# Attention and soft mixture of experts in one layer: the slots loaded transposed, their norm moved onto the logits, lambda and V moved ahead

**Trace summary.** How to read it: one execution, slowest core, us unless ns; L and a number is a source line. 1 busy time by engine, 2 the same in 40 slices (tenths; PEclk the granted TensorE clock), 3 DMA queues, 4 the chain that set the end, 5 groups by cost and what they waited for, 6 DMA issues and landing times.

```text
span 239.5 us, 4517 instructions; the slowest of 8 cores (237.1 to 239.5 us)
## 1 busy us (share of the span) xinstructions
PE 222.1 (93%) x1606; PEld 183.1 (76%) x1606; DVE 187.0 (78%) x373; ACT 154.9 (65%) x440; POOL 106.7 (45%) x150
## 2 busy tenths in 40 slices
PE   7985899999999999999899799989999999999980
PEld 2653787668777777876779677769999999999970
DVE  0785878959997969888515787949779999999864
ACT  0347687869999979977740179835654997975000
POOL 9700264445446997899870550000000096590013
PEclk9999589999999999999999999999999999999997
DMA  7922597791369993000899400000399993000002
GB/s 210 280 83 86 124 183 121 188 174 30 88 155 160 214 410 130 0 0 4 252 313 330 159 3 0 1 0 3 90 297 302 304 308 107 0 3 0 0 3 89
DMA packets 9286, 31.15 MB, mean 130 GB/s; under 512 B 1456, under 2 KB 2480, under 8 KB 6960
## 3 DMA queue, kind: packets, MB, share of 16 engines
q1 hardware_dynamic: 8976, 29.68, 45.5%
q10 hardware_dynamic: 288, 1.18, 1.5%
HBM read 27.19 MB, written 3.67 MB: 129 GB/s over the span
## 4 chain that ended last, share of the span: by engine, by line
PE 63%; DVE 22%; ACT 6%; POOL 4%; issue 3%; POOLq 0%; DVEq 0%
PE psum L605 12%; PE psum L579 7%; PE psum L530 5%; DVE w_lo L1219 5%; PE psum L746 5%; PE psum L628 4%; ACT prob L843 4%; PE psum L511 3%; PE psum L589 3%; PE psum L664 3%; DVE h_hi L1211 3%; POOL prob L948 2%; DVE h_lo L1212 2%; DVE logits L1242 2%; PE psum L730 2%
## 5 line engine op out<-in xcount | busy, mean ns | idle before, releaser
L843 ACT ACTIVATE prob<-psum,neg_max 128x512 f32<-128x512 f32 (+3 forms) x128 | 66.6, 549 | 9.6 <-DVE neg_max L1103 6.9
L1103 DVE TENSOR_REDUCE neg_max<-psum 128x1 f32<-128x384 f32 (+1 forms) x96 | 44.1, 501 | 2.8 <-PE psum L589 1.6
L605 PE MATMUL psum<-ident,prob 128*128 128x128 f32 x320 | 42.7, 274 | 0.7 <-POOL prob L948 0.7
L948 POOL TENSOR_SCALAR prob<-prob,lam_sum,inv_sum 128x128 f32<-128x128 f32 (+1 forms) x64 | 38.8, 620 | 7.3 <-DVE inv_sum L1113 6.4
L579 PE MATMUL psum<-k_stack,q_stack 128*128 128x512 f32 (+3 forms) x128 | 39.8, 387 | 2.2 <-ACT prob L843 2.2
L605 PEld LDWEIGHTS psum<-ident,prob 128*128 128x128 f32 x320 | 35.8, 141 | 4.3 <-issue 2.8
L746 PE MATMUL psum<-slots_t,w 128*128 128x128 f32 x256 | 30.0, 275 | 0.9 <-ACT slots_t L886 0.9
L746 PEld LDWEIGHTS psum<-slots_t,w 128*128 128x128 f32 x256 | 29.3, 192 | 1.2 <-issue 1.1
L579 PEld LDWEIGHTS psum<-k_stack,q_stack 128*128 128x128 f32 x128 | 22.2, 199 | 9.6 <-ACT prob L843 5.0
L843 ACT ACTIVATION_READ_ACCUMULATOR prob<-psum,neg_max 128x1 f32 x128 | 29.1, 227 | 0.0
L589 PE MATMUL psum<-mask_b,ident_b 128*128 128x256 bf16 (+1 forms) x80 | 21.5, 269 | 0.0
(11 more groups left out here) (158 smaller groups left out, 481.2 us busy)
## 6 DMA issues: line engine op xcount, KB each, us to landing
w<-in_w SPq DMA_DIRECT2D x16, 1024.0 KB, 9.6
qk_scr<-stage SPq DMA_DIRECT2D x12, 256.0 KB
q_stack<-qk_scr SPq DMA_DIRECT2D x6, 256.0 KB, 5.6
k_stack<-qk_scr SPq DMA_DIRECT2D x6, 256.0 KB, 6.7
slot_raw<-in_slot ACTq DMA_DIRECT2D x1, 1024.0 KB, 7.4
b_sb<-in_b SPq DMA_DIRECT2D x1, 1024.0 KB, 10.9
first<-in_first SPq DMA_DIRECT2D x1, 784.0 KB, 5.4
w_qk<-in_w_qk SPq DMA_DIRECT2D x1, 768.0 KB, 7.7
```

Source lines behind the costliest of these rows:

```text
L605: last = mm(t_bank(n)[:, col + P * (qt - j):col + P * (qt - j) + P], prob[a % P_SLOTS][:, branch, P_COL[qt] + P * j:P_COL[qt] + P * j + P] ...
L843: last = ac(prob[a % P_SLOTS][:, branch, P_COL[qt]:P_COL[qt] + KEYS[qt]], s_bank(n)[:, col:col + KEYS[qt]], ACT.Exp, scale=-1.0, bias=neg_ ...
L948: last = g.tensor_scalar(p2, p2, lam_sum1[:, a, qt:qt + 1], inv_sum2[:, a, qt:qt + 1], ALU.mult, ALU.mult)
L1103: last = v.tensor_reduce(neg_max[:, a, branch, qt:qt + 1], s_bank(n)[:, col:col + KEYS[qt]], AX.X, ALU.min)
```

**Timings so far.**

| | us |
|---|---|
| median of 3 runs | 241.73 (241.13 to 242.03) |
| the profiled execution | 241.51 |
| its span, slowest core (of 237.1 to 239.5) | 239.5 |
| TensorE busy | 222.1 (93%) |
| VectorE busy | 187.0 (78%) |
| ScalarE busy | 154.9 (65%) |
| GpSimd busy | 106.7 (45%) |

**Computes.**

```python
lam = exp(sum(lq1 * lk1)) - exp(sum(lq2 * lk2)) + 0.8              # one value for each head
attn = softmax(causal(Q1 @ K1.T) / 4) - lam * softmax(causal(Q2 @ K2.T) / 4)
O = attn @ V;  O = O / sqrt(mean(O * O) + 1e-5) * rms_scale * 0.2
x = layernorm(x + O @ Wo.T)

rmsnorm = lambda x, gamma: x / max(norm(x), 1e-12) * sqrt(256) * gamma
xn = rmsnorm(x, norm_gamma);  sn = rmsnorm(slot_embeds, slot_norm_gamma)
logits = einsum("bnd,esd->bnes", xn, sn)
dispatch = softmax(logits, over n);  combine = softmax(logits, over e and s)
slots = einsum("bnd,bnes->besd", xn, dispatch)
eo = gelu(slots @ w1 + b1) @ w2 + b2
x = layernorm(x + einsum("bmd,bnm->bnd", eo, combine))
```

**Modification.**

- The slots also come transposed from DRAM (`slot_t`), straight into `sn_t`. The 16 transposes on TensorE (SN), their evictions on ScalarE (SE) and the multiplications by norm and gamma on VectorE (NS) go. Gamma is applied where x transposed leaves PSUM; the slots' inverse norm becomes the scale of the exp and of the copy of the logits, and the negated maximum gets a small multiplication of its own.
- x is put into PSUM by ScalarE (WR) instead of by a matmul with the identity, and the output projection adds to it.
- Lambda's steps (LD, LA, LP, LR) stand in the opening, between 8 and 6 warm-up matmuls (FI) in place of the 20. `lam_in` is loaded from ScalarE's queue. The replicated selector `sel` is filled by ScalarE (RP) instead of VectorE.
- The four V steps move from units 15.0 to 21.1 to units 1.7 to 8.8, with banks of their own. The second Q and K group from unit 4 goes to 13, and the other numbers of the tables shift a little.
- The loads after the first wait for it; `w_qk` comes in two parts, and `w_v` before the second.

```diff
-N_WARM = 20
+N_WARM = (8, 6)
...
-HEAD_STEPS = (("CR", 0, 6.5), ("CD", 0, 6.9), ("T", 0, 10.6), ("T", 1, 11.2), ("TE", 0, 11.6), ("T", 2, 12.2),
-              ("TE", 1, 14.2), ("TE", 2, 14.7))
-GROUP_STEPS = (("PW", 0, 31.1), ("PV", 0, 32.5), ("PV", 1, 38.4), ("PV", 3, 40.6), ("PV", 2, 43.5), ("OC", 0, 47.6),
-               ("OS", 0, 49.4), ("MS", 0, 50.3), ("MR", 0, 52.4), ("RW", 0, 55.8), ("RT", 0, 56.6), ("RX", 0, 59.5))
-QK_STEPS = (("QH", 7.1), ("Q0", 0), ("Q1", 1.2), ("QL", 9.7), ("Q2", 3.6), ("QK", 5.5))
-QK_FROM = {(2, 0): 4, (2, 1): 7, (3, 0): 22, (3, 1): 26}
-OPENING = (("Q0", 0, 0), ("Q1", 0, 0), ("Q0", 0, 1), ("Q2", 0, 0), ("QK", 0, 0), ("Q1", 0, 1), ("Q2", 0, 1),
-           ("QH", 0, 0), ("QK", 0, 1), ("SH", 0, 0), ("QH", 0, 1), ("QL", 0, 0), ("QL", 0, 1), ("SH", 0, 1),
-           ("SV", 0, 0), ("Q0", 1, 0), ("MB", 0, 0), ("SV", 0, 1), ("SV", 1, 1), ("SV", 2, 1), ("Q1", 1, 0),
-           ("SV", 3, 1), ("Q2", 1, 0), ("SV", 1, 0), ("QK", 1, 0))
-EARLY_STEPS = (("QH", 1, 0, 0.1), ("QL", 1, 0, 1.2), ("Q0", 1, 1, 0.3), ("Q1", 1, 1, 0.7), ("SV", 2, 0, 2.1),
-               ("Q2", 1, 1, 1.4), ("QK", 1, 1, 2.4), ("QH", 1, 1, 3.2), ("SV", 3, 0, 4.9), ("QL", 1, 1, 4.2),
-               ("LD", 0, 0, 2.2), ("LA", 0, 0, 3.6), ("LP", 0, 0, 3.2), ("LR", 0, 0, 6.2), ("V", 0, 0, 15.0),
-               ("VE", 0, 0, 17.2), ("V", 1, 0, 18.3), ("VE", 1, 0, 21.5), ("V", 2, 0, 20.5), ("VE", 2, 0, 21.5),
-               ("V", 3, 0, 21.1), ("VE", 3, 0, 23.1), ("SS", 0, 0, 14.9), ("SS", 1, 0, 20.1), ("SS", 2, 0, 21.6),
-               ("SS", 3, 0, 22.5), ("NS", 0, 0, 23.2), ("NS", 1, 0, 25.9), ("NS", 2, 0, 29.4), ("NS", 3, 0, 33.7),
-               ("SN", 0, 0, 36.1), ("SE", 0, 0, 37.1), ("SN", 0, 1, 38.3), ("SE", 0, 1, 39.1), ("SN", 1, 0, 40.1),
-               ("SE", 1, 0, 41.1), ("SN", 1, 1, 41.8), ("SE", 1, 1, 43.4))
-LATE_PV = (("PW", 0, 69.9), ("PV", 0, 72.2), ("PV", 1, 72.8), ("PV", 3, 75.2), ("PV", 2, 75.5))
+HEAD_STEPS = (("CR", 0, 6.7), ("CD", 0, 7.3), ("T", 0, 10.2), ("T", 1, 11.8), ("TE", 0, 11.6), ("T", 2, 12.0),
+              ("TE", 1, 14.1), ("TE", 2, 14.9))
+GROUP_STEPS = (("PW", 0, 32.4), ("PV", 0, 32.5), ("PV", 1, 38.6), ("PV", 3, 41.9), ("PV", 2, 43.1), ("OC", 0, 46.8),
+               ("OS", 0, 47.4), ("MS", 0, 49.8), ("MR", 0, 53.7), ("RW", 0, 57.2), ("RT", 0, 56.9), ("RX", 0, 59.5))
+QK_STEPS = (("QH", 7.7), ("Q0", 0.5), ("Q1", 1.6), ("QL", 9.4), ("Q2", 3.5), ("QK", 5.6))
+QK_FROM = {(2, 0): 13, (2, 1): 17, (3, 0): 22, (3, 1): 28}
+OPENING = (("FI", 0, 0), ("LP", 0, 0), ("LD", 0, 0), ("LA", 0, 0), ("FI", 1, 0), ("RP", 0, 0),
+           ("Q0", 0, 0), ("Q1", 0, 0), ("LR", 0, 0), ("Q0", 0, 1), ("Q1", 0, 1), ("Q2", 0, 0), ("QK", 0, 0), ("Q2", 0, 1),
+           ("QK", 0, 1), ("QH", 0, 0), ("SH", 0, 0), ("QL", 0, 0), ("QH", 0, 1), ("SH", 0, 1), ("QL", 0, 1),
+           ("Q0", 1, 0), ("Q1", 1, 0), ("SV", 0, 0), ("MB", 0, 0), ("SV", 0, 1), ("SV", 1, 0), ("Q2", 1, 0),
+           ("SV", 1, 1), ("SV", 2, 1), ("QK", 1, 0), ("SV", 3, 1))
+EARLY_STEPS = (("QH", 1, 0, 0.7), ("QL", 1, 0, 2.2), ("Q0", 1, 1, 0.1), ("Q1", 1, 1, 0.7), ("SV", 2, 0, 3.5),
+               ("Q2", 1, 1, 1.1), ("QK", 1, 1, 1.5), ("QH", 1, 1, 2.2), ("SV", 3, 0, 5.5), ("QL", 1, 1, 5.8),
+               ("V", 0, 0, 1.7), ("VE", 0, 0, 4.2), ("V", 1, 0, 4.4), ("VE", 1, 0, 6.5), ("V", 2, 0, 6.5),
+               ("VE", 2, 0, 7.5), ("V", 3, 0, 8.8), ("VE", 3, 0, 10.6), ("SS", 0, 0, 21.8), ("SS", 1, 0, 23.1),
+               ("SS", 2, 0, 25.0), ("SS", 3, 0, 25.4), ("NS", 0, 0, 27.0))
+LATE_PV = (("PW", 0, 68.4), ("PV", 0, 70.4), ("PV", 1, 70.9), ("PV", 3, 73.2), ("PV", 2, 75.9))
 FILLERS = (0, 0, 0, 3, 5)
...
-    return order + [
...
+MISC = [x for x in ORDER if x[0] in ("QK", "SH", "LP", "V", "MS", "RT")]
...
-for step, bank in ((("QK", 0, 0), 2), (("QK", 0, 1), 3), (("QK", 1, 0), 4), (("QK", 1, 1), 5), (("LP", 0, 0), 6)):
+for step, bank in ((("QK", 0, 0), 2), (("QK", 0, 1), 3), (("QK", 1, 0), 4), (("QK", 1, 1), 5), (("LP", 0, 0), 6),
+                   (("V", 0, 0), 4), (("V", 1, 0), 6), (("V", 2, 0), 5), (("V", 3, 0), 7)):
     MISC_BANK[MISC.index(step)] = bank
...
-        disp_stat = keep("disp_stat", [P, 3, E])
+        disp_stat = keep("disp_stat", [P, 4, E])
         h_hi0 = keep("h_hi0", [P, HC, S], F32R)
-        slot_gamma = keep("slot_gamma", [P, D])
+        slot_gamma = keep("slot_gamma", [P, DC])
         slot_at = top[0]
         w1_sb, w2_sb, w2_lo = [], [], []
...
                 sp.dma_start(first[:], t["first"]).then_inc(first_in, 16)
-                for dst, name, s in ((w_qk, "w_qk", qk_in), (mask, "mask", mask_in), (ident, "ident", ident_in),
-                                     (lam_in, "lam_in", lam_in_s), (w_v, "w_v", v_in)):
+                sp.wait_ge(first_in, 16)
+                for dst, name, s in ((mask, "mask", mask_in), (ident, "ident", ident_in)):
                     sp.dma_start(dst[:], t[name]).then_inc(s, 16)
+                sp.dma_start(w_qk[:, 0:1], t["w_qk"][:, 0:1]).then_inc(qk_in, 16)
+                sp.dma_start(w_v[:], t["w_v"]).then_inc(v_in, 16)
+                sp.dma_start(w_qk[:, 1:], t["w_qk"][:, 1:]).then_inc(qk2_in, 16)
                 def load_stack(hg, b):
                     n = 2 * hg + b
...
                     if (a, b) == (1, 1):
+                        sp.dma_start(slot_raw[:], t["slot"]).then_inc(slot_in, 16)
+                        for dst, name in ((sn_t, "slot_t"), (slot_gamma, "slot_gamma")):
+                            sp.dma_start(dst[:], t[name]).then_inc(slot_t_in, 16)
                         for dst, name in ((rms_col, "rms_col"), (head_mean, "head_mean"), (gamma, "gamma")):
                             sp.dma_start(dst[:], t[name]).then_inc(const_in, 16)
-                for n in range(SN_PIECES):
-                    sp.wait_ge(misc_ready, misc("SN", n // 2, n % 2) + 1)
+                sp.wait_ge(slot_squares, 4)
+                for k in range(2, 4):
+                    sp.wait_ge(stage_out[k], 32)
                 for dst, name, s in ((w_o, "w_o", wo_in), (x_res, "x", x_in), (b1_sb, "b1", b_in), (b2_sb, "b2", b_in)):
                     sp.dma_start(dst[:], t[name]).then_inc(s, 16)
...
-                pe.wait_ge(warm_ready, 1)
-                for _ in range(N_WARM):
-                    mm(psum[:, 0, :], warm[:, 0:P], warm[:], start=True, stop=True)
                 for kind, a, b in ORDER:
                     if (kind, a, b) in MISC or kind in Q_STEPS:
                         n = misc("QK" if kind in Q_STEPS else kind, a, b)
...
                             pe.wait_ge(qk_in, 16)
+                        if (kind, a, b) == ("Q0", 2, 0):
+                            pe.wait_ge(qk2_in, 16)
                         step = Q_STEPS.index(kind)
                         c, cols = step % DC, slice(N // 2 * (step // DC), N // 2 * (step // DC) + N // 2)
                         w = w_qk[:, a - 1, b, c, :] if a else w_qk0[:, c, P * b:P * b + P]
                         last = mm(misc_bank(n)[:, cols], w, x_t[:, c, cols], start=c == 0, stop=c == DC - 1)
                         if kind == "QK":
                             last.then_inc(misc_ready, 1)
+                    elif kind == "FI":
+                        pe.wait_ge(warm_ready, 1)
+                        for _ in range(N_WARM[a]):
+                            mm(psum[:, 0, :], warm[:, 0:P], warm[:], start=True, stop=True)
                     elif kind == "SH":
                         pe.wait_ge(sel_ready, 1)
@@ -551,14 +563,6 @@
                         pe.wait_ge(lam_ones, 1)
                         pe.wait_ge(lam_split, 1)
                         mm(misc_bank(n)[:, 0:H], ones[:], lam_sel[:], start=True, stop=True).then_inc(misc_ready, 1)
-                    elif kind == "SN":
-                        if (a, b) == (0, 0):
-                            pe.wait_ge(ident_in, 16)
-                            pe.wait_ge(slots_normed, 4)
-                        for e in range(4):
-                            last = nc.tensor.transpose(misc_bank(n)[:, P * e:P * e + P],
-                                                       slot_n[:, 4 * b + e, P * a:P * a + P], ident[:])
-                        last.then_inc(misc_ready, 1)
                     elif kind == "S":
                         n, hg = s_seq(a, b), a // GH
                         if a % GH == 0 and b == 0 and hg:
...
                         last.then_inc(misc_ready, 1)
-                    elif kind == "WR":
-                        pe.wait_ge(exp_done, NU * H - S_BANKS + a + 1)
-                        pe.wait_ge(x_in, 16)
-                        mm(psum[:, a, 0:D], ident[:], x_res[:, a, :], start=True, stop=False)
                     elif kind == "WO":
                         if (a, b) == (0, 0):
                             pe.wait_ge(wo_scaled, 1)
+                        if a == 0:
+                            pe.wait_ge(x_placed, b + 1)
                         pe.wait_ge(*misc_read(misc("RT", a, 0)))
```

(99 more changed lines are left out.)

**Predicted.** The prediction took the attention to be bound by TensorE, with VectorE and ScalarE close behind. It summed 1.3 + 3.0 + 1.8 + 0.6 - 0.7 = 6.0 us, so 235.8 us, range 232.3 to 239.8.

**Effect.** New time over old: 1.013, so slower.

| | before | changed |
|---|---|---|
| median of 4 runs, us | 241.43 (241.09 to 242.03) | 244.86 (243.12 to 245.72) |
| the profiled execution | 241.51 | 243.12 |
| slowest core's span | 239.5 | 240.8 |
| fastest core's span | 237.1 | 235.2 |
| mean of the eight spans | 238.6 | 237.4 |

The changed kernel is slower by 1.3%: ratio 1.013, interval 1.0068 to 1.0192. On another chip it was slower too (ratio 1.010, 1.0067 to 1.0142). The rows on spans are of one profiled execution each, and that of the changed kernel is the fastest of its four; in the other three the mean of the eight spans was 239.4 to 240.1 us. So the mean core did not clearly become faster. What grew is the distance between the cores, here from 2.4 to 5.6 us, and the time is that of the slowest. On the other chip the mean core took 241.6 us before and 241.3 after, the slowest 242.9 and 244.9.

A forecast was written before the change was run, and what follows sets the result against it.

The forecast's parts named there:

- The one sentence of the prediction on the slower side: Fewer warm-up matmuls and waits for lambda and first load lower TensorE's clock, early V delays softmax: 243.5 us, chance 0.05.
- The opening: Before the first projection: with 14 warm-up matmuls in place of 20, the projections start about 1.3 us earlier.
- V fills the idle time and saves the clock: V fills 3.3 us idle before 25 us and shortens the lower-clock stretch, which costs 3.2 us: 3 us back.
- The slots' transposes: Four groups of four transposes, 0.52 us each, leave a stretch where TensorE is full: 1.8 us less.
- the room on VectorE and ScalarE: The slots' multiplications on VectorE and evictions on ScalarE go, making room for the rest; no size of its own.
- x by ScalarE: Takes 0.6 us off the chain at 125 us.
- The small multiplication for each maximum: One more small operation for each of eight maxima, with its wait, partly hidden: 0.7 us of loss.

The follow-up runs named there:

- both causes mended: Changed kernel with GpSimd's second-stack memset waiting for lam_sel and the slots' loads waiting for the second group's stacks, against the kernel before: 0.9858 (0.9812 to 0.9904).

**Why the prediction was wrong.**

The forecast was 6.0 us less, 235.8 us; the changed kernel took 244.9 us against 241.4, slower by 1.3%. The step that failed is a cost put at nothing. The sum has no term for TensorE's wait for lambda among the warm-up matmuls, which took 3.8 to 5.8 us on four of the eight cores, and none for its waits for the stacks of the head groups, 3.9 to 5.9 us in total on every core.

**The main cause of the loss: a VectorE operation held by a GpSimd memset, with TensorE behind it.** The change puts lambda between the warm-up matmuls. Its last multiplication, 32x16 elements from SBUF to SBUF, takes 0.22 us if it starts while GpSimd is free. In the changed kernel, where it started after 5.00 us, it met GpSimd's 3.51 us memset of the next stack and ended only with it or later. Core 2 of the changed kernel, VectorE, then GpSimd (start us, us, engine, line, operation):

```profile
4.90 0.16 DVE L1081 TENSOR_REDUCE lam_dot<-lam_dot 32x1 f32<-32x16 f32 x1
5.33 3.21 DVE L1084 TENSOR_SCALAR lam_sel<-lam_in,lam_dot 32x16 f32<-32x16 f32 x1 [0.27 <-ACT lam_dot L845]
9.30 0.17 DVE L1089 TENSOR_SCALAR neg_lam<-psum 128x16 f32<-128x16 f32 x1 [0.76 <-PE psum L565]
```

```profile
1.20 3.52 POOL L939 MEMSET q_stack<- 128x4096 f32 x1
...
5.00 3.51 POOL L945 MEMSET q_stack<- 128x4096 f32 x1
8.45 1.83 POOL L946 MEMSET k_stack<- 128x2048 f32 x1
```

The operation starts at 5.33 and ends at 8.54, when the memset does. Between the two long memsets lie 0.3 us, and the landing of `lam_in` (3.0 to 5.7 us after its issue) decides which side a core comes on. The late landing is a cost of its own: on the core where it took 5.7 us, the multiplication began at 7.12 us, and 2.4 of TensorE's 3.8 us of waiting would have come without the memset (estimate: 7.12 + 0.22 less the 4.91 us at which TensorE was ready). Behind the wait TensorE's pace was also low: on the four held cores the next six warm-up matmuls began 0.43 us apart, on core 3 the last four 0.22 us apart, and on two of the held cores the granted clock averaged 0.66 from 9 to 17 us. Held cores began their scores at 19.5 to 22.6 us, where all had begun at 14.9 to 16.2, and both profiled executions of the changed kernel had four of them among the eight. With the memset made to wait for that multiplication, and nothing else altered, the kernel took 0.993 of the time before (0.9893 to 0.9969) on a second chip; unaltered it took 1.010 (1.0067 to 1.0142) on a third. On one and the same chip, with the slots' loads moved in both kernels, the memset's order alone made 0.986 (0.9812 to 0.9904) out of 1.001 (0.9981 to 1.0041). In the same traces a reduction on VectorE (0.16 us at 4.30 us on core 5, inside the first memset) and the multiplication from PSUM above (0.17 us at 9.30 us, inside the third) were not held.

The Trainium skill, "SBUF — State Buffer", section "Who interferes with whom", says that `tensor_scalar` and casts can take the port pair that VectorE shares with GpSimd, for the whole instruction, that "the other **fully blocks**", and that a `tensor_reduce` never contends on this chip. The trace agrees: the multiplication and the memset end within 0.03 us of each other, and the reduction was not held.

The prediction had the trace of this effect before it: the selector's four casts took VectorE 4.2 us before, at 2.2 us each, beside the same memsets. It read this as time that moves to ScalarE and did not ask why a cast of 128x64 elements takes 2 us, nor what else on VectorE would now run there. Another core of that trace holds the answer: the fourth cast, of 128x32 elements, took 1.87 us on core 3, beside the last memset, and 0.16 us on core 2, where it began at 10.27 us as that memset had ended. On ScalarE the four took 0.21 to 0.26 us each after the change. The one sentence of the prediction on the slower side did name gaps while TensorE waits for lambda, a lower clock and 243.5 us, but gave slower a chance of 0.05. It had no word of the memset, so it was near the cause and not on it. Its 243.5 does not come out as it is told either: 3.2 us more than 241.8 are 245.0, and with the terms for the slots, x and the maxima 243.3.

**The opening, forecast 1.3 us: reached on one core of eight, wrong for the time.** Of the four cores that are not held, core 3 started its projections at 7.15 instead of 8.76 us, and the other three 0.3 to 0.4 us earlier than before. The 8.8 us of the forecast was the latest core; before, the cores started at 7.4 to 8.8. Cores 5 and 7 waited for lambda only 0.23 us, but all six warm-up matmuls behind that began 0.43 us apart, and their first scores came no earlier than before (16.2 and 16.3 us). The slowest core started at 11.9 us. With the 14 warm-up matmuls in one piece and lambda back at its old place, the projections began at 6.0 to 7.1 us on all eight cores of the second chip.

**V fills the idle time and saves the clock, forecast 3.0 us: it did, and part was given back.** TensorE is busy 7.15 to 8.0 of 8 us from 17 to 25 us (4.7 before), and the clock from 25 to 35 us is 1.00 on all cores (0.69 to 0.82 before). What was missed is what a faster TensorE runs into. Before, on core 3, the last load of the second group's stacks was issued at 32.5 us and needed at 41.9 us: 9.4 us for a load that took up to 8.5. Changed, on the same core, it was issued at 28.7 us and needed at 36.3 us, so 7.5 us are left; and with the slots' 2 MB put into the same stretch it took 10.2 us. The wait is the difference, 2.7 us: 1.9 us less time left, a load 1.7 us longer, less the 0.9 us of slack that had been there. TensorE stands for 2.1 to 3.0 us there on the eight cores, and for 1.6 to 3.0 us again between 64 and 72 us. For the second wait the change itself took the slack away: it moved the third group's projections (`QK_FROM` (2, 0), called the second in the list of changes) from unit 4 to unit 13. Before, that group's last stack landed at 53.4 to 57.0 us and was needed at 66.9 to 68.9; changed, on core 3, it landed at 66.1 and was needed at 63.7. Core 3 of the changed kernel (us, then PE, PEld, DVE, ACT and POOL busy, clock, DMA share, GB/s):

```profile
25.00:35.00 10.00, 9.96 (x64) 7.28 (x64) 7.42 (x17) 10.00 (x37) 5.52 (x11) 1.00 1.01 159
35.00:48.00 13.00, 10.30 (x62) 8.44 (x61) 8.00 (x22) 8.10 (x30) 4.36 (x9) 0.87 0.81 221
...
58.00:75.00 17.00, 14.54 (x118) 10.06 (x117) 11.45 (x24) 12.36 (x47) 7.50 (x15) 0.90 0.83 166
```

Each wait takes its own time and then, on about half of the cores, a fall of the clock: 0.84 to 0.89 from 35 to 48 us on four cores, 0.90 to 0.93 from 58 to 75 us on five. Before, both stretches had 1.00. With the slots' loads put behind the landing of the second group's stacks the kernel gained 0.7% on one chip, where the two intervals overlap slightly, and 0.9% in a comparison across two chips. With lambda back at its old place and the slots' loads left alone, the first wait was gone on seven of eight cores, so the wait comes with the earlier TensorE, and the slower load lengthens it. The rest of the waits (0.4 to 2.6 us each) stayed, and their cause is only partly settled: with the third group's projections 3 units earlier the first wait fell to 0 to 1.2 us, the second grew to 1.7 to 4.6 us, and no change of the time could be told. The projections at unit 4 again were not tried.

**The slots' transposes, 1.8 us, and the room on VectorE and ScalarE: not seen by itself.** The four groups of 0.52 us that the term was taken from make 2.1 us, not 1.8. From first to last scores all cores gained, 0.5 to 5.8 us where the terms summed to 4.8, with 3.9 to 5.9 us of new waits in it. With both causes mended the cores needed 90.8 to 95.6 us, on the second chip, where the kernel before was not traced.

**x by ScalarE, forecast 0.6 us: right in size.** From the last scores to the first logits, 25.6 to 25.8 us became 24.9 to 25.0 on all cores. Other steps of that stretch shifted too, and x was not tried alone.

**The small multiplication for each maximum, forecast 0.7 us of loss: right in size.** From the first logits to the first expert matmul, 22.3 to 22.4 us became 23.1 on all cores. The chain shows it as 0.16 us behind each maximum where VectorE is on the path:

```profile
147.08 0.70 DVE disp_stat L1190
147.78 0.02 issue
147.81 0.16 DVE disp_stat L1191
147.97 0.08 DVE disp_stat L1196
```

So the two small terms at the end were priced right, the opening too high, and the transposes stay open. Wrong above all was that nothing was asked of the places into which work moved. With both causes mended the kernel took 0.986 of the time before (0.9812 to 0.9904), where 0.975 had been forecast. The 1.1% between them were not taken apart; the waits for the stacks that are left stand in them.

**What to carry to other kernels.**

When a step moves to another time, look at what the other engines do then: a tiny VectorE operation with its data in SBUF ended only with a long GpSimd memset, and whatever waits for it waits too. A duration that doesn't fit the size of an operation (2.2 us for 128x64 elements) is a warning to follow up before anything else is put beside it. And when the engine that bounds a stretch is relieved, go through the loads that it needs next: here they had 0.3 to 2.2 us of slack, and a wait of a few microseconds costs its own length and often the clock behind it. On several cores, compare the slowest, not the mean: on the third chip the mean core stayed (241.6 and 241.3 us) and the slowest went from 242.9 to 244.9 us.

**What the runs showed of the hardware.**

- A VectorE `tensor_scalar` of 32x16 f32 from SBUF to SBUF took 0.22 us alone and 0.36 to 4.9 us when it started within one of GpSimd's long memsets, by how much of it was left. A `tensor_tensor` (0.16 us at 4.10 us on a core whose memset ran until 4.72 us) and a `tensor_scalar` reading PSUM (0.17 us) were not held.
- On one core in each of three executions the hold outlasted the memset beside which it began: 4.67, 4.71 and 4.91 us, until 10.3 us, over the end of the first memset at 8.5 us to that of the next, which began with no gap.
- Waits of TensorE of 1.8 to 3.0 us in busy stretches were followed by a clock average of 0.84 to 0.93 in windows of 13 to 17 us on some cores and by 1.00 on others, in the same execution.
- With 2 MB of loads issued right behind a stack's loads, the slowest of these landed 9.2 to 11.0 us after its issue; with the 2 MB issued only after it had landed, 8.2 to 9.1 us (eight cores each, one chip). The 2 MB stood later in the same queue.
